# First transfers joined, half of a context group turned before the query projection, skew transfers interleaved, scoring step fused

**Trace summary.** One profiled execution on the slowest core, in us unless ns is written; L12 is line 12 of the kernel. 1 busy time (PEld: TensorE's weight loads), 2 busy tenths in 40 slices (PEclk: granted clock), 3 DMA queues, 4 the chain that ended last, 5 costly groups with the idle time before them and its releaser, 6 DMA issues.

```text
span 111.5 us, 2595 instructions; the slowest of 8 cores (109.2 to 111.5 us)
## 1 busy us (share of the span) xinstructions
PE 100.8 (90%) x1036; PEld 75.1 (67%) x1036; DVE 75.9 (68%) x206; ACT 60.0 (54%) x135; POOL 10.5 (9%) x19
## 2 busy tenths in 40 slices
PE   1999899799898999999999999999879897999990
PEld 1999789347455343436978877976468596997660
DVE  4440478999999248073399756999698276979941
ACT  5020338546565634998410224889654788799700
POOL 3100003323423000000000100000000006000000
PEclk9999999999999999999999999999985999999999
DMA  2899999999999999999999974769887000000002
GB/s 89 135 318 287 311 297 324 361 315 222 232 341 334 326 306 276 251 299 360 324 324 334 353 258 118 181 197 181 242 235 276 23 0 6 0 6 0 0 0 94
DMA packets 13323, 23.79 MB, mean 213 GB/s; under 512 B 892, under 2 KB 4990, under 8 KB 13312
## 3 DMA queue, kind: packets, MB, share of 16 engines
q1 hardware_dynamic: 13312, 23.63, 71.0%
HBM read 22.32 MB, written 1.31 MB: 212 GB/s over the span
## 4 chain that ended last, share of the span: by engine, by line
PE 58%; DVE 15%; ACT 13%; DMA 8%; issue 2%; SPq 0%; DVEq 0%; ACTq 0%
PE s_ps L571 9%; PE t_ps L529 7%; PE t_ps L649 6%; PE s_ps L550 6%; ACT xt_area L359 5%; DMA wk_area<-skew 5%; PE t_ps L563 4%; PE t_ps L519 4%; DMA skew<-wk_area 3%; PE s_ps L707 3%; DVE xt_area L991 3%; PE t_ps L831 3%; PE s_ps L649 3%; ACT raw_area L424 2%; DVE raw_area L988 2%
## 5 line engine op out<-in xcount | busy, mean ns | idle before, releaser
L359 ACT COPY xt_area<-t_ps 128x384 f32<-128x384 f32 (+1 forms) x26 | 10.7, 481 | 6.2 <-PE t_ps L563 6.0
L921 DVE BATCH_NORM_STATS2 kst<-raw_area 128x6 f32<-128x384 f32 (+1 forms) x26 | 12.6, 545 | 0.6 <-DMA raw_area<-in_ctx 0.6
L529 PE MATMUL t_ps<-zeros_h 128*96 128x96 f16 x160 | 10.0, 233 | 2.4 <-ACT warm L348 2.4
L563 PEld LDWEIGHTS t_ps<-ident_f,raw_area 128*128 128x128 f32 (+1 forms) x78 | 8.3, 142 | 4.9 <-issue 4.8
L529 PEld LDWEIGHTS t_ps<-zeros_h 128*96 128x96 f16 x160 | 9.8, 149 | 2.4 <-POOL ident_f L317 2.4
L571 PE MATMUL s_ps<-xt_area,a_sb 128*64 128x512 f32 (+1 forms) x48 | 9.8, 516 | 1.5 <-ACT xt_area L359 1.5
L563 PE MATMUL t_ps<-ident_f,raw_area 128*128 128x128 f32 (+1 forms) x78 | 10.6, 274 | 0.2 <-ACT xt_area L359 0.2
L331 POOL TENSOR_TENSOR krs<-kve,minus_half 128x4 f32<-128x4 f32 (+1 forms) x7 | 6.8, 964 | 23.4 <-DVE kve L929 23.4
L417 ACT ACTIVATE junk<-raw_area 128x1024 f16<-128x1024 f32 x8 | 8.4, 1056 | 0.8 <-DMA raw_area<-in_W2T 0.6
L417 ACT ACTIVATE junk<-xt_area 128x1024 f16<-128x1024 f32 x8 | 8.4, 1055 | 0.4
L853 PE MATMUL s_ps<-awv,w1t 128*128 128x128 f16 x128 | 7.3, 219 | 0.2 <-ACT awv L490 0.2
(11 more groups left out here) (183 smaller groups left out, 186.1 us busy)
## 6 DMA issues: line engine op xcount, KB each, us to landing
raw_area<-in_ctx SPq DMA_DIRECT2D x12, 384.0 KB, 9.8
xt_area<-in_W1T SPq DMA_DIRECT2D x4, 1024.0 KB, 9.6
raw_area<-in_W2T SPq DMA_DIRECT2D x4, 1024.0 KB, 12.9
wk_area<-in_xWq SPq DMA_DIRECT2D x4, 256.0 KB, 5.7
xwo<-in_xWo SPq DMA_DIRECT2D x1, 1024.0 KB, 15.5
awq<-in_aWq SPq DMA_DIRECT2D x1, 1024.0 KB, 12.2
awk<-in_aWk SPq DMA_DIRECT2D x1, 1024.0 KB, 14.1
awv<-in_aWv SPq DMA_DIRECT2D x1, 1024.0 KB, 16.4
```

Source lines behind the costliest of these rows:

```text
L359: act.copy(xT[j // CH][:, :, u, at:at + m], tb[i % 3][:, 0:KC * P].rearrange("p (c k) -> p c k", c=KC)[:, :, 0:m]).then_inc(s["key_taken"], 1)
L529: pe.matmul(bank[0:96, 0:96], zeros_h[:, :], zeros_h[:, :], start=True, stop=True)
L563: ins = pe.transpose(tb[i % 3][:, c * P:c * P + m], raw[0:m, u, j, c * P:(c + 1) * P], ident_f[0:m, 0:m])
L921: dve.bn_stats(kst[0:m, g, k, :], raw[0:m, u, j, 0:DC]).then_inc(s["key_stats"], 1)
```

**Timings so far.**

| | us |
|---|---|
| time, median of 2 runs | 114.6 (113.79 to 115.41) |
| the profiled execution | 113.18 |
| span of its slowest core | 111.5 |
| spans of all cores | 109.2 to 111.5 |

**Reference program.**

```python
x = x + xattn(layernorm(x), ctx)      # layernorm twice on x, once on ctx (384 wide), E = 512, one head
x = x + attn(layernorm(x))            # 16 heads of 32, relative positions, clip at 1e5
x = x + ffn(layernorm(x))             # ternary weights, exact gelu, hidden 2048

# xattn
q = layernorm(x, ln1) @ Wq + bq;  k = layernorm(ctx, ln2) @ Wk + bk;  v = layernorm(ctx, ln2) @ Wv + bv
out = softmax(q @ k.T * E ** -0.5) @ v @ Wo + bo
# attn: scores = clip(q @ k.T / sqrt(32)) + q . rel_emb[i - j], softmax, @ v, @ Wo + bo
# ffn: w_t = clip(round(w / mean|w|), -1, 1); gelu(x @ w_t1.T + b1) @ w_t2.T + b2
```

**Change tried.**

- The vectors become columns of `x`'s rows, and both come in one transfer. Right behind it comes the first sample's part of context group 0, which stood behind all query and key weights.
- TensorE transposes these two tiles before the query projection, ScalarE copies them out before the queries, and VectorE takes their statistics before it waits for the queries. The idle matmuls (`keep_warm`) ahead of the first transposes go from 50 to 45, and the 15 behind them are gone.
- The widening of the reciprocal deviations moves from VectorE to GpSimd.
- The product with the reciprocal deviations and the maximum over a chunk become one VectorE instruction instead of two.
- The eight small matmuls for the shift `cq` move from before the fifth tile's transposes to behind the last tile's; VectorE instead of ScalarE takes them out.
- The first half of the skew is stored behind the second part of W2, the third part of W2 is cut in two, and each piece stands between skew transfers: store 0, W2 part 3a, load 0, store 1, W2 part 3b, load 1.

```diff
@@ -23,8 +23,9 @@
 
-    B, L, D = A["x"].shape
-    _, S, DC = A["ctx"].shape
+    B, S, DC = A["ctx"].shape
+    D = A["xv"].shape[1] - NVEC
+    L = A["xv"].shape[0] // B
     E = A["xWq"].shape[1]
...
@@ -71,9 +72,9 @@
         zeros_h = sb("zeros_h", [P, 96], F16)
-        vec = sb("vec", [P, NVEC])
         relT = sb("relT", [P, REL])
-        x_sb = sb("x_sb", [P, D])
+        xv_sb = sb("xv_sb", [P, D + NVEC])
+        x_sb, vec = xv_sb[:, 0:D], xv_sb[:, D:D + NVEC]
         brow = sb("brow", [P, 2 * D])
...
@@ -212,7 +213,8 @@
         CHUNKS = tuple(range(NCH - 2)) + (NCH - 1, NCH - 2)
-        TILES = [(j, u) for g in GROUPS for j in range(2 * g, min(2 * g + 2, NJ)) for u in range(2)]
+        TILES = [(j, u) for u in range(2) for j in range(2)]
+        TILES += [(j, u) for g in GROUPS[1:] for j in range(2 * g, min(2 * g + 2, NJ)) for u in range(2)]
 
...
@@ -260,17 +262,21 @@
 
+            def context_rows(u, g):
+
+                full = A["ctx"][u, 0:FT * P, :].rearrange("(p j) d -> p j d", j=FT)
+                return raw[:, u, 2 * g:2 * g + 2, 0:DC], full[:, 2 * g:2 * g + 2, :]
+
             def context(g):
 
-                for u in range(2):
+                for u in range(0 if g else 1, 2):
                     if 2 * g < FT:
-                        full = A["ctx"][u, 0:FT * P, :].rearrange("(p j) d -> p j d", j=FT)
-                        sp.dma_start(raw[:, u, 2 * g:2 * g + 2, 0:DC], full[:, 2 * g:2 * g + 2, :]).then_inc(raw_loaded[g], 16)
+                        sp.dma_start(*context_rows(u, g)).then_inc(raw_loaded[g], 16)
                     else:
...
 
-            sp.dma_start(x_sb[:, :], A["x"].rearrange("b l d -> (b l) d")).then_inc(s["x_loaded"], 16)
-            sp.dma_start(vec[:, :], A["vec"]).then_inc(s["vec_loaded"], 16)
+            sp.dma_start(xv_sb[:, :], A["xv"]).then_inc(s["x_loaded"], 16)
+            sp.dma_start(*context_rows(0, 0)).then_inc(s["ctx0_loaded"], 16)
             for c in range(KD):
...
@@ -292,15 +298,22 @@
             sp.wait_ge(s["weighted"], NCH)
-            for i in range(4):
-                if i == 3:
-                    for half in range(2):
-                        skew_store(sp, half)
-                    for half in range(2):
-                        skew_load(sp, half)
-                    weight(awo[:, :, :], "aWo", "awo_loaded")
-                src = A["W2T"].rearrange("(c p) f -> p c f", p=P)[:, i * (KF // 4):(i + 1) * (KF // 4), :]
-                sp.dma_start(w2raw[i], src).then_inc(w2_loaded[i], 16)
+
+            def second_weight(i, first, n):
+
+                src = A["W2T"].rearrange("(c p) f -> p c f", p=P)[:, i * (KF // 4) + first:i * (KF // 4) + first + n, :]
+                sp.dma_start(w2raw[i][:, first:first + n, :], src).then_inc(w2_loaded[i], 16)
+
+            second_weight(0, 0, 4)
+            second_weight(1, 0, 4)
+            skew_store(sp, 0)
+            second_weight(2, 0, 2)
+            skew_load(sp, 0)
+            skew_store(sp, 1)
+            second_weight(2, 2, 2)
+            skew_load(sp, 1)
+            weight(awo[:, :, :], "aWo", "awo_loaded")
+            second_weight(3, 0, 4)
             sp.wait_ge(s["xv_ps"], 3)
...
@@ -330,8 +343,19 @@
 
+            def widen_rstd(n):
+
+                g = GROUPS[n]
+                m = rows_of(g)
+                pool.wait_ge(s["key_rstd"], n + 1)
+                for j in range(2 * g, min(2 * g + 2, NJ)):
+                    x = 2 * (j % 2)
+                    pool.tensor_copy(spread_krs(j)[0:m, :].rearrange("p (u q) -> p u q", u=2),
+                                     krs[0:m, g, x:x + 2].unsqueeze(2).to_broadcast([m, 2, L])).then_inc(s["key_widened"], 1)
+
             for n in range(NG):
                 key_rstd(n)
+                widen_rstd(n)
 
...
@@ -346,7 +370,7 @@
             act.activation(warm[:, :], ones_f[:, 0:1], ACT.Exp, bias=0.0, scale=1.0).then_inc(s["warmed"], 1)
-            act.wait_ge(s["vec_loaded"], 16)
+            act.wait_ge(s["x_loaded"], 16)
             act.wait_ge(s["x_turned"], 1)
...
@@ -359,6 +383,7 @@
 
+            key_out(GROUPS[0], range(0, 2))
             for e in range(KE - 1):
...
@@ -371,9 +396,7 @@
                 act.copy(kT[:, c, :], hbank[2][:, c * P:(c + 1) * P]).then_inc(s["a0_taken"], 1)
-            key_out(GROUPS[0])
-            act.wait_ge(s["cq_ps"], 1)
-            act.activation(cq, hbank[3][:, P:P + 1], ACT.Identity, bias=0.0, scale=SCALE).then_inc(s["cq_taken"], 1)
+            key_out(GROUPS[0], range(2, 4))
             for n in range(1, 4):
...
@@ -409,7 +432,7 @@
 
-                act.wait_ge((w1_loaded + w2_loaded)[i], 16)
+                act.wait_ge((w1_loaded + w2_loaded)[i], 32 if i == 6 else 16)
                 flat = (w1raw + w2raw)[i].rearrange("p a b -> p (a b)")
...
@@ -531,13 +554,12 @@
             pe.wait_ge(s["warmed"], 1)
-            keep_warm(tb[0], 10)
+            keep_warm(hbank[0], 9)
             pe.wait_ge(s["ln_done"], 1)
...
             ins.then_inc(s["x_turned"], 1)
-            keep_warm(tb[0], 3)
             def project_by_source(dsts, w, kk, src, loaded, done, final=None):
...
@@ -556,7 +578,10 @@
                     m = width(j)
-                    pe.wait_ge(raw_loaded[j // 2], 32)
+                    if j < 2:
+                        pe.wait_ge((s["ctx0_loaded"], raw_loaded[0])[u], 16)
+                    else:
+                        pe.wait_ge(raw_loaded[j // 2], 32)
                     if i >= 3:
...
@@ -578,7 +603,7 @@
                 if n == NCH - 1:
-                    pe.wait_ge(s["chunk_scaled"], 1)
+                    pe.wait_ge(s["cq_taken"], 1)
                 elif n:
...
@@ -586,12 +611,13 @@
 
+            turn_keys(0, 2)
             pe.wait_ge(s["xT_taken"], KD // 2)
...
             project_by_source(((hbank[2], 0), (hbank[2], P), (hbank[2], 2 * P)), xwkT, KE, qT, xwk_loaded, {2: "a_ps"}, final="xq_taken3")
-            turn_keys(0, 3)
+            turn_keys(2, 1)
 
...
@@ -599,12 +625,6 @@
 
-            pe.wait_ge(s["a0_taken"], KC)
-            pe.wait_ge(s["b_q"], KE)
-            pe.matmul(hbank[3][:, P:P + 1], qb, ones_f[:, 0:1], start=True, stop=False)
-            for c in range(KC):
-                ins = pe.matmul(hbank[3][:, P:P + 1], kT[:, c, :], col("xattn_ln2_b", c), start=False, stop=(c == KC - 1))
-            ins.then_inc(s["cq_ps"], 1)
             turn_keys(4, 4)
...
@@ -621,11 +641,18 @@
             scores(1, 2)
-            pe.wait_ge(s["cq_taken"], 1)
             for c in range(KC):
...
             turn_keys(23, 3)
+
+            pe.wait_ge(s["chunk_max"], 1)
+            pe.wait_ge(s["a0_taken"], KC)
+            pe.wait_ge(s["b_q"], KE)
+            pe.matmul(hbank[0][:, 0:1], qb, ones_f[:, 0:1], start=True, stop=False)
+            for c in range(KC):
+                ins = pe.matmul(hbank[0][:, 0:1], kT[:, c, :], col("xattn_ln2_b", c), start=False, stop=(c == KC - 1))
+            ins.then_inc(s["cq_ps"], 1)
 
...
@@ -901,7 +928,6 @@
             layer_norm(0, x_sb[:, :], y[:, :], twice=True)
-            dve.wait_ge(s["vec_loaded"], 16)
             dve.tensor_reduce(bmax, cols("ffn_b1", KF), AX.X, ALU.max, apply_absolute_value=True).then_inc(s["b1_reduced"], 1)
...
@@ -911,16 +937,22 @@
 
+            def early_stats():
+
+                dve.wait_ge(s["ctx0_loaded"], 16)
+                for k, (i, j, u) in enumerate(tiles_of(0)[0:2]):
+                    dve.bn_stats(kst[:, 0, k, :], raw[:, u, j, 0:DC]).then_inc(s["key_stats"], 1)
+
             def key_stats(n):
...
                 x = len(tiles)
-                dve.wait_ge(raw_loaded[g], 32)
+                dve.wait_ge(raw_loaded[g], 32 if n else 16)
                 for k, (i, j, u) in enumerate(tiles):
+                    if n == 0 and u == 0:
+                        continue
                     dve.bn_stats(kst[0:m, g, k, :], raw[0:m, u, j, 0:DC]).then_inc(s["key_stats"], 1)
-                if n:
-                    widen_rstd(n - 1)
                 for k, (i, j, u) in enumerate(tiles):
...
@@ -928,25 +960,14 @@
 
-            def widen_rstd(n):
-
-                g = GROUPS[n]
-                m = rows_of(g)
-                dve.wait_ge(s["key_rstd"], n + 1)
-                for j in range(2 * g, min(2 * g + 2, NJ)):
-                    x = 2 * (j % 2)
-                    dve.tensor_copy(spread_krs(j)[0:m, :].rearrange("p (u q) -> p u q", u=2),
-                                    krs[0:m, g, x:x + 2].unsqueeze(2).to_broadcast([m, 2, L])).then_inc(s["key_widened"], 1)
-
             def chunk_scale(n):
...
                 v = lg[:, keys_in(ch)]
-                dve.tensor_tensor(v, chunk(ch), v, ALU.mult).then_inc(s["chunk_scaled"], 1)
-                dve.wait_ge(s["chunk_scaled"], n + 1)
-                dve.tensor_reduce(mx[:, n:n + 1], v, AX.X, ALU.max).then_inc(s["chunk_max"], 1)
+                dve.tensor_tensor_reduce(out=v, in0=chunk(ch), in1=v, op0=ALU.mult, op1=ALU.max, scale=1.0, scalar=-3.4e38,
```

(18 more changed lines are left out.)

**After the run.** The kernel now needs 3.3% more time.

| | kernel before | kernel after |
|---|---|---|
| time, the quickest runs | 113.39 to 115.41 us (5 runs) | 116.83 to 118.0 us (4 runs) |
| ratio, 95% interval | 1 | 1.033 (1.021 to 1.044) |
| the profiled execution | 113.18 us | 116.83 us |
| spans of the cores in it | 109.2 to 111.5 us | 112.2 to 115.1 us |
| granted TensorE clock of the cores | 0.985 to 1.0 | 0.955 to 1.0 |

The change made the kernel slower by 3.3%.

A forecast was written before the change was run, and what follows sets the result against it. TensorE, in turn with ScalarE's copies, bounds it through context scoring, the skew round trip around 75 us. About 1.1 us gained, about 0.6 lost, net put at about 0.7 plus small items: 113.5 us, between 112.0 and 115.0.

The forecast's parts named there:

- The early gain, 1.1 us: Start to end of context stage: fewer idle matmuls, small matmuls and two ScalarE copies off the chain; about 1.1 us saved.
- The skew, a cost of 0.6 us: Skew round trip: second store behind the first store's wait and a load; about 0.6 us lost.
- the 0.7 that it uses: Whole kernel: net gain of about 0.7 us, before some more from the small items.
- from the small items: Place not named: some more gain on top of the net 0.7 us, without its own size.
- Traffic may be given back by emptier queues: Skew transfers: what W2's third part adds in traffic may be offset by emptier queues; no size given.
- strongest other way: Skew and query projection: W2's pieces and late store prolong both transfers over 1.8 us, weight wait eats early gain; 115.3 us.
- The price of 115.3 us: Whole kernel: time forecast if both skew transfers lengthen by over 1.8 us and the query projection waits for weights.

**Why the prediction was wrong.**

The prediction said 113.5 us, slightly faster, and gave slower by over 2% a chance of 0.06. The kernel took 1.033 times the time before. The main cause is the new order of the skew transfers: with that order put back and all else of the change kept, the time was 1.004 of before (0.996 to 1.012); with that order alone put into the kernel before it was 1.045 (1.038 to 1.052).

**The early gain, 1.1 us: right in direction, too large.** The prediction took 0.2 us (0.4 less 0.2 for slower transfers) from fewer idle matmuls and 0.8 to 1.0 us from the eight small matmuls and two copies that leave the chain ahead of the first scores. Over the eight cores the first scores start at 20.47 us in the median instead of 21.20, and the weighting of the context at 40.58 instead of 41.26: 0.7 us. The first part did not come: the query projection starts at 8.15 us in the median, against 7.96 before. Between the slowest cores of the two kernels the gain at the weighting is 0.34 us; on the later kernel's the fifth tile, the first of context group 1, now waits for its transfer, and TensorE stood 1.00 us until 18.43 us for it (four of the eight cores wait so, for 0.2 to 1.0 us). The bytes in front of that group didn't change, so work that starts earlier can run into the same landing. With the old skew order and the rest of the change the weighting starts at 41.07 us, 0.2 us earlier than before. This term was mis-sized by looking at the engines' durations without asking when the next data lands.

**The skew, a cost of 0.6 us: the failed step.** The skew is the relative-position term, stored to DRAM in two halves and loaded back shifted; VectorE adds each half to the scores when it has come back. The prediction saw that the second store would stand behind the wait for the first, but booked only that wait (from 70.81 us, where the store began before, to about 71.4), without the issues of the load and of the store itself behind it, and left the durations as they were. Between the slowest cores of the two kernels the second store began 1.42 us later than before and took 6.13 us instead of 3.64; the load took 3.90 instead of 5.08. That is 1.42 + 2.49 - 1.18 = 2.73 us, the 2.74 us by which the second addition is late (82.31 against 79.57), and measured from the data being ready it is 3.1 us, as the kernel was 0.34 us ahead there; in the medians of eight cores it is 2.9 us (11.2 against 8.3). In the kernel before, the second store was under way at 70.81 us, before the first had landed; afterwards it is issued only when the first has landed, and behind the first load. With W2 part 2 wholly ahead of the stores, so that nothing of it stands beside the second, that store still took 4.3 to 5.3 us, and the cores took 114.05 us in the median, where those of the kernel before took 111.3. On one such core (core 3) the transfer engines moved next to nothing (at most 20 GB/s) for some 3 us around its landing: from 75.5 us to the landing at 77.47, nearly 2 us of that store's 5.24, only some 12 KB moved.

The sum that gave 113.5 us does not close either: 1.1 us of gain less 0.6 is 0.5, not the 0.7 that it uses, and no row stands behind the remaining 0.4 us "from the small items".

**"Traffic may be given back by emptier queues": not so.** With both stores issued early but the two pieces of W2 between them and the loads, the kernel took 1.037 (1.027 to 1.046) of before: the second store took 5.7 to 6.2 us on six cores and 4.2 on two, against 3.4 to 3.6 before, and the first load took 6.8 to 7.8 us behind the megabyte of W2. So W2's traffic does prolong these transfers. Either ingredient, the late store or W2 in front of the loads, is enough for most of the loss; they hold different things, the late store the second half's load, and W2 in front of the loads the first half's.

**The clock: not in the sum at all.** On the slowest core TensorE stood idle from 78.9 to 81.3 us, waiting for exponentials, and its granted clock then was 0.5 from 82 to 90 us. With 75 idle matmuls in the two waits of the kernel after, the clock of the cores was 0.985 to 1.0 and they took 112.8 instead of 113.7 us in the median, in separate runs. From the second addition to the end they took 31.8 us in the median instead of 32.4. So the clock is 0.6 to 0.9 us of the loss, and most of the rest is the late load.

**What the prediction had as its strongest other way** was this very place: both skew transfers longer by over 1.8 us, and the query projection held up by its weights. Of the transfers only the store grew so (by 2.49 us between the slowest cores; the load got 1.18 us shorter). The projection waited for its weights on one core of eight, for 0.40 us. The price of 115.3 us left out the clock.

**What stays open.** How much of the second store's 4.9 to 6.1 us is its queueing behind the first load, how much W2's traffic and how much the landing was not separated. The 0.9 us of the clock rests on runs that were not taken side by side. That ScalarE's wait for W2's second piece does no harm rests on 12 cores at 114.25 us and on a profile in which all cores ran at a clock of 0.81 to 0.82.

**What to carry to other kernels.**

Two independent store-and-reload pairs on one issuing engine are better issued with all stores first, then all loads (111.0 us of median core span here, against 114.05 with store, load, store, load): the store that stood behind a load waiting for a landing was issued 1.78 us after its data was ready here (69.96 us, 71.74 us), and the transfers were empty around both landings (on one core 1 us around the first and 3 us around the second, where on core 1 of the kernel before no half microsecond from 68.5 to 86 us moved less than 29 GB/s). When such a reload sets the end, keep bulk transfers behind it and not in front of it (with W2's pieces in front the time was 1.037 of before here). When an early stage is made to start sooner, look up the landing of the next data it needs first (here TensorE stood 1.00 us for it), and when a wait grows by 2 or 3 us ask what the idle matmul engine's clock will do (here it was 0.5 from 82 to 90 us, after a wait of 2.36 us).

**What the runs showed of the hardware that was not expected.**

- With W2 ahead of the stores (core 3), all but some 12 KB of the second store had moved by 75.5 us, it was seen to land at 77.47 us, and the dependent load, issued at 77.49 us, moved at most 10 KB before 78.5 us.
- The fused multiply and maximum of a chunk is recorded as 0.69 us, as long as the multiply alone before, and a record of 0.08 us for the maximum. The last chunk on core 6 of the kernel after, then on core 1 of the kernel before (timeline; start us, us):

```profile
41.01 0.69 DVE L969 CUSTOM_DVE_ANT_0 pb_area<-s_ps,pb_area 128x512 f32<-128x512 f32 x1 [1.56 <-ACT pb_area L407]
41.62 0.08 DVE L969 DVE_READ_ACCUMULATOR2_ANT small<- 128x1 f32 x1
41.74 0.16 DVE L1023 TENSOR_REDUCE small<-small 128x1 f32<-128x4 f32 x1
```
```profile
41.31 0.69 DVE L947 TENSOR_TENSOR pb_area<-s_ps,pb_area 128x512 f32<-128x512 f32 x1 [1.59 <-ACT pb_area L384]
42.03 0.69 DVE L949 TENSOR_REDUCE small<-pb_area 128x1 f32<-128x512 f32 x1
42.76 0.16 DVE L1002 TENSOR_REDUCE small<-small 128x1 f32<-128x4 f32 x1
```

  The reduction over the chunks starts 0.73 us after the fused instruction, where it was 1.45 us after the product. With the two copies per group that went to GpSimd (0.53 us a pair there), it makes VectorE 3.7 us less busy, and none of it shows in the end (1.004 of before with the old skew order): on the slowest cores' chains no VectorE work stands before 69.61 us in the kernel before and 66.35 us in the kernel after.
